# An LSTM layer in four sweeps: four exact projections continued in the bank of their coarse tile, a planned order of products and copies, and the x remainders moved to GpSimd

## What was changed

Four full tiles, gates 5 and 7 of half 1 and 5 and 6 of half 0, no longer start anew: their bank still holds the coarse tile ("hi" products, with its first part of h0 in half 0), and only "lo" and "cross" are added to it. That makes 112 products after the first sixteen into 104. Four of them, the "lo" products of the two tiles of half 1, stand ahead of step 1. Which bank a tile uses, the order of the first products and of all others, how many a step takes, and which copy stands in which step on ScalarE and VectorE, are now tables. The remainders x_lo = x - x_hi are computed on GpSimd instead of VectorE, at the head of its list for half 1 and after the parts of h0 for half 0. The remainders wh_lo are made in four pieces of 512 elements instead of eight of 256. The warm-up matmuls on ones are 6 instead of 20 ahead of the first product and 4 instead of 8 ahead of step 1, and the three in step 1 are gone. GpSimd's zeroing covers only the first four columns of each state.

```diff
-WARM_UP = 20
-BRIDGE = (3, 8)
+WARM_UP = 6
+BRIDGE = (3, 4)
...
-WLO_PIECES = 8
-WLO_AT = 4
+WLO_PIECES = 4
...
-PRODUCTS = [(tile, kind, k) for tile in range(REGIONS, len(TILES)) for kind in (("hi", "lo", "cross") if TILES[tile][2] else ("hi",))
-            for k in range(BLOCKS)]
-STEP_PRODUCTS = [0,0]+[4]*4+[7]*9+[6]*5+[3]
...
+FIRST_ORDER = (0, 1, 5, 6, 7, 2, 3, 4)
+COARSE = [(1, r, False) for r in FIRST_ORDER] + [(0, r, False) for r in range(REGIONS)]
+FULL = [(1, r, True) for r in (5, 7, 0, 1, 2, 3, 4, 6)] + [(0, r, True) for r in (5, 6, 0, 1, 2, 3, 4, 7)]
+NUMBER = {tile: n + 1 for kind in (COARSE, FULL) for n, tile in enumerate(kind)}
+
+BANK_USERS = {
+    3: [(1, 3, False), (0, 1, False), (0, 4, False), (1, 0, True), (1, 3, True), (0, 0, True), (0, 7, True)],
+    4: [(1, 4, False), (0, 2, False), (0, 5, False), (0, 5, True), (0, 3, True)],
+    5: [(1, 5, False), (1, 5, True), (0, 6, False), (0, 6, True), (0, 4, True)],
+    6: [(1, 6, False), (0, 0, False), (0, 3, False), (0, 7, False), (1, 1, True), (1, 4, True), (0, 1, True)],
+    7: [(1, 7, False), (1, 7, True), (1, 2, True), (1, 6, True), (0, 2, True)],
+}
+BANK_OF = {tile: bank for bank, tiles in BANK_USERS.items() for tile in tiles}
+BANK_OF.update({(1, r, False): r for r in range(GATE_BANKS)})
+TILE_BEFORE = {after: tile for tiles in BANK_USERS.values() for tile, after in zip(tiles, tiles[1:])}
+KEPT = {after for after, tile in TILE_BEFORE.items() if after[2] and tile == (after[0], after[1], False)}
+
+
+def kinds_of(tile):
+    return ("lo", "cross") if tile in KEPT else ("hi", "lo", "cross") if tile[2] else ("hi",)
+
+
+def products(tile, *kinds):
+    return [(tile, kind, k) for kind in kinds or kinds_of(tile) for k in range(BLOCKS)]
+
+
+AHEAD = products((1, 5, True), "lo") + products((1, 7, True), "lo")
+PRODUCTS = products((1, 5, True), "cross")
+for r in range(3):
+    PRODUCTS += products((0, r, False))
+PRODUCTS += products((1, 7, True), "cross")
+for r in range(3, REGIONS):
+    PRODUCTS += products((0, r, False))
+PRODUCTS += products((1, 0, True)) + products((0, 5, True), "lo") + products((1, 1, True)) + products((0, 6, True), "lo")
+for r in (2, 3, 4):
+    PRODUCTS += products((1, r, True))
+PRODUCTS += products((0, 5, True), "cross") + products((1, 6, True)) + products((0, 6, True), "cross")
+for r in (0, 1, 2, 3, 4, 7):
+    PRODUCTS += products((0, r, True))
+STEP_PRODUCTS = [0, 2, 6, 2, 4, 4, 5, 5, 5, 3, 5, 5, 5, 5, 6, 6, 6, 7, 7, 6, 6]
+assert sum(STEP_PRODUCTS) == len(PRODUCTS), (sum(STEP_PRODUCTS), len(PRODUCTS))
...
-COPIES = {"act": [(0, WHOLE), (1, WHOLE), (4, FEW), (2, WHOLE), (5, FEW), (7, FEW), (6, REST_OF_HALF), (5, REST_OF_HALF), (3, REST_OF_HALF)],
-          "dve": [(3, FEW), (6, FEW), (7, REST_OF_HALF), (4, REST_OF_HALF)]}
-
-
-FIRST_PRODUCTS = [(0, tile) for tile in range(5)] + [(1, 0), (1, 1), (1, 2), (0, 5), (1, 3), (0, 6), (1, 4), (0, 7), (1, 5), (1, 6), (1, 7)]
-LATER_COARSE = [tile for tile in range(REGIONS, len(TILES)) if not TILES[tile][2]]
-for tile in LATER_COARSE:
-    COPIES["act" if NUMBER[tile] % 2 else "dve"].append((tile, WHOLE))
-COARSE_FROM = {1: (range(REGIONS), FEW), HALF // 2: (range(REGIONS), REST_OF_HALF), HALF: (LATER_COARSE, WHOLE)}
+COPIES = {"act": [((1, 1, False), WHOLE), ((1, 5, False), WHOLE), ((1, 6, False), WHOLE), ((1, 7, False), WHOLE), ((1, 2, False), WHOLE),
+                  ((1, 3, False), FEW), ((1, 3, False), REST_OF_HALF)] + [((0, r, False), WHOLE) for r in (0, 2, 3, 5, 7)],
+          "dve": [((1, 0, False), WHOLE), ((1, 4, False), FEW), ((1, 4, False), REST_OF_HALF)]
+                 + [((0, r, False), WHOLE) for r in (1, 4, 6)]}
+FIRST_PRODUCTS = ([(0, (1, r, False)) for r in (0, 1, 5, 6, 7)]
+                  + [(k, (1, r, False)) for k, r in ((1, 0), (1, 1), (1, 5), (0, 2), (1, 6), (0, 3), (1, 7), (0, 4), (1, 2), (1, 3), (1, 4))])
+COARSE_FROM = {1: (COARSE[:REGIONS], FEW), HALF // 2: (COARSE[:REGIONS], REST_OF_HALF), HALF: (COARSE[REGIONS:], WHOLE)}
+
+ACT_COPIES = {1: (1, 3, REST_OF_HALF), 3: (0, 0, WHOLE), 4: (0, 2, WHOLE), 5: (0, 3, WHOLE), 6: (0, 5, WHOLE), 7: (0, 7, WHOLE)}
+DVE_COPIES = {1: (1, 4, REST_OF_HALF), 3: (0, 1, WHOLE), 5: (0, 4, WHOLE), 6: (0, 6, WHOLE)}
+ACT_CUTS = {2: 1, 8: 1, 9: 1, 10: 1, 12: 1, 13: 1, 14: 1, 15: 1, 16: 1, 17: 1, 18: 1, 19: 1, 20: 2, 21: 2}
+DVE_RESTS = {4: 1, 9: 1, 10: 1, 11: 1, 13: 1, 14: 1, 15: 1, 16: 1, 17: 1, 18: 1, 19: 1, 20: 1, 21: 2, 22: 2}
+EYE_AT = 11
+WLO_AT = (2, 7, 8, 12)
...
+            def rest_x(half, k):
+
+                pool.wait_ge(s_xhi[half][k], 1)
+                nc.gpsimd.tensor_tensor(x_lo[:, k, places(half)], x_sb[:, places(half), k], x_hi[:, k, places(half)].bitcast(F32),
+                                        ALU.subtract).then_inc(s_xlo[half], 1)
+
+            rest_x(1, 0)
+            rest_x(1, 1)
...
+            rest_x(0, 0)
+            rest_x(0, 1)
...
             first_gate(sig_if[:, 0, 0], R_IFG[0][0], ACT.Sigmoid).then_inc(s_sig_if[0], 1)
-            cut_coarse(0, WHOLE)
+            cut_coarse(1, 1, WHOLE)
+            first_gate(tanh_g[:, 1], R_IFG[1][2], ACT.Tanh).then_inc(s_tanh_g[1], 1)
+            cut_coarse(1, 5, WHOLE)
+            first_gate(sig_o[:, 0], R_O[0], ACT.Sigmoid)
+            cut_coarse(1, 6, WHOLE)
+            first_gate(sig_o[:, 1], R_O[1], ACT.Sigmoid).then_inc(s_sig_o, 1)
+            cut_coarse(1, 7, WHOLE)
             first_gate(tanh_g[:, 0], R_IFG[0][2], ACT.Tanh).then_inc(s_tanh_g[0], 1)
-            cut_coarse(1, WHOLE)
             first_gate(sig_if[:, 1, 0], R_IFG[1][0], ACT.Sigmoid).then_inc(s_sig_if[1], 1)
-            first_gate(tanh_g[:, 1], R_IFG[1][2], ACT.Tanh).then_inc(s_tanh_g[1], 1)
-            first_gate(sig_o[:, 0], R_O[0], ACT.Sigmoid)
-            first_gate(sig_o[:, 1], R_O[1], ACT.Sigmoid).then_inc(s_sig_o, 1)
-            cut_coarse(4, FEW)
-            cut_coarse(2, WHOLE)
+            cut_coarse(1, 2, WHOLE)
+            cut_coarse(1, 3, FEW)
             for m in range(BLOCKS):
                 act.wait_ge(s_c[m], 1)
                 nc.scalar.activation(tanh_c[:, m], own(c, m), ACT.Tanh).then_inc(s_tanh_c[m], 1)
-            cut_coarse(5, FEW)
-            cut_coarse(7, FEW)
...
-                before = tile - TILE_BANKS if tile >= REGIONS + TILE_BANKS else GATE_BANKS + tile % TILE_BANKS
-                if TILES[before][2]:
+                before = TILE_BEFORE[tile]
...
+                if kind == kinds_of(tile)[0] and k == 0:
+                    take_bank(tile)
...
-                        done = initial(tile, ((PARTS, wh_hi), (PARTS - 1, wh_lo)))
+                        done = initial(tile, ((wh_hi, range(tile in KEPT, PARTS)), (wh_lo, range(PARTS - 1))))
...
-                        pe.wait_ge(s_tanh_g[0], t + 1)
-                        keep_warm(BRIDGE[0])
...
+            for tile, kind, k in AHEAD:
+                project(tile, kind, k)
+            coarse_copied(pe, ((1, TOP_BANK, False), (1, 0, False)), WHOLE)
...
+                    if t in DVE_COPIES:
+                        copy_coarse(*DVE_COPIES[t])
                     if t == 1:
-                        copy_coarse(7, REST_OF_HALF)
                         dve.wait_ge(s_x[0], 16)
                         nc.vector.tensor_copy(x_hi[:, 0, places(0)], x_sb[:, places(0), 0]).then_inc(s_xhi[0][0], 1)
-                    if t == 2:
-                        copy_coarse(4, REST_OF_HALF)
-                        rest_x(0, 0)
-                    if t == 3:
-                        rest_x(0, 1)
-                    if WLO_AT <= t < WLO_AT + WLO_PIECES:
-                        rest_wh(t - WLO_AT)
-                    for tile in tiles_done(t, full=False):
-                        if (tile, WHOLE) in COPIES["dve"]:
-                            copy_coarse(tile, WHOLE)
-                    for tile in tiles_done(t - 1, full=True):
+                    if t in WLO_AT:
+                        rest_wh(WLO_AT.index(t))
+                    for tile in full_tiles_at(DVE_RESTS, t):
...
-            rest_x(1, 0)
-            rest_x(1, 1)
-            largest(0, 0)
-            largest(0, 1)
-            largest(1, 0)
-            dve.wait_ge(s_zero, 5)
-            first_c(0)
-            largest(1, 1)
+            dve.wait_ge(s_bias, 16)
+            dve.wait_ge(s_sig_if[0], 1)
+            copy_coarse(1, 0, WHOLE)
+            for k in range(BLOCKS):
+                for part in range(2):
+                    largest(k, part)
             dve.wait_ge(s_wmax, W_PIECES + 1)
             nc.vector.tensor_reduce(w_max[:, :], w_max_of[:, :], AX_X, ALU.max).then_inc(s_wmax, 1)
             dve.wait_ge(s_wmax, W_PIECES + 2)
             nc.vector.tensor_scalar(row_pow2[:, :].bitcast(I32), w_max[:, :].bitcast(I32), EXPONENT, None,
                                     ALU.bitwise_and).then_inc(s_wmax, 1)
-            first_c(1)
+            dve.wait_ge(s_zero, 5)
+            first_c(0)
             dve.wait_ge(s_row, 1)
```

(101 more changed lines are left out.)

## The program it belongs to

```python
xW = jnp.einsum('ntd,dg->ntg', x, Wx) + b          # x: (32, 256, 256), Wx: (256, 1024)
def step(carry, xw_t):
    prev_h, prev_c = carry
    a = xw_t + prev_h @ Wh                         # Wh: (256, 1024)
    i = sigmoid(a[:, :H]); f = sigmoid(a[:, H:2*H])
    o = sigmoid(a[:, 2*H:3*H]); g = tanh(a[:, 3*H:])
    next_c = f * prev_c + i * g
    next_h = o * tanh(next_c)
    return (next_h, next_c), next_h
_, hs = scan(step, (h0, zeros), swapaxes(xW, 0, 1))
return x + swapaxes(hs, 0, 1)                                      # float32
```

## The kernel as it stood

| | |
|---|---|
| time, median of 3 runs | 165.29 us (165.12 to 165.32) |
| profiled execution, its own time | 164.28 us |
| its span, slowest core | 162.5 us (cores 159.9 to 162.5) |
| mean granted TensorE clock of the cores | 0.980 to 1.000 |
| TensorE matmul busy | 149.4 us (92%), 2556 matmuls |
| VectorE busy | 115.0 us (71%) |
| ScalarE busy | 93.7 us (58%) |
| GpSimd busy | 17.5 us (11%) |
| TensorE's share of the chain that ended last | 84% |

### Profiler output for the unedited kernel

The page is one execution under the profiler, slowest core; times in us unless marked ns, Lnnn a source line. Parts: engine busy times, 40 slices in busy tenths (PEclk is TensorE's granted clock), DMA queues, the critical chain, the costliest instruction groups (busy, mean ns, idle before and its releaser), DMA issues.

```text
span 162.5 us, 6534 instructions; the slowest of 8 cores (159.9 to 162.5 us)
## 1 busy us (share of the span) xinstructions
PE 149.4 (92%) x2556; PEld 126.1 (78%) x2558; DVE 115.0 (71%) x584; ACT 93.7 (58%) x448; POOL 17.5 (11%) x35
## 2 busy tenths in 40 slices
PE   6289978899999999999899999999999999999970
PEld 2035546568787777789899999999999999999970
DVE  1149679998998978776857666666666676867775
ACT  3030868778778776765655655655654554554550
POOL 6056140000000000000000000000011122122121
PEclk9999999999999999999999999999999999999997
DMA  3898000000000000000000000000000020100110
GB/s 65 187 269 277 12 4 4 0 4 0 0 4 2 4 0 0 6 4 0 6 0 4 4 4 0 4 8 0 4 4 4 2 71 4 65 6 4 71 48 17
DMA packets 2485, 4.75 MB, mean 29 GB/s; under 512 B 528, under 2 KB 1040, under 8 KB 2448
## 3 DMA queue, kind: packets, MB, share of 16 engines
q1 hardware_dynamic: 2448, 4.27, 9.4%
HBM read 3.22 MB, written 1.05 MB: 26 GB/s over the span
## 4 chain that ended last, share of the span: by engine, by line
PE 84%; DVE 8%; issue 5%; ACT 2%; DVEq 0%
PE psum L617 38%; PE psum L605 20%; PE psum L536 17%; PE psum L529 7%; DVE xw_coarse L723 2%; PE psum L560 1%; DVE prod L803 1%; DVE prod L798 1%; ACT sig_if L465 1%; ACT tanh_c L474 1%; DVE x_lo L728 1%; DVE c L809 1%; DVE h_hat L758 1%; DVE ones L716 0%; DVE verdict L943 0%
## 5 line engine op out<-in xcount | busy, mean ns | idle before, releaser
L617 PE MATMUL psum<-h_hat,wh_hi 128*128 128x64 f16 x880 | 56.2, 193 | 1.0 <-DVE h_hat L758 1.0
L465 ACT ACTIVATE sig_if<-psum 128x128 f32<-128x128 f32 x110 | 30.9, 281 | 33.8 <-PE psum L617 33.6
L617 PEld LDWEIGHTS psum<-h_hat,wh_hi 128*128 128x128 f16 x880 | 40.6, 97 | 2.4 <-DVE h_hat L758 1.8
L617 PE MATMUL psum<-h_hat,wh_lo 128*128 128x64 f16 x576 | 42.4, 192 | 0.0
L798 DVE TENSOR_TENSOR prod<-sig_if,c 128x64 f32<-128x64 f32 x110 | 24.6, 224 | 25.0 <-ACT sig_if L465 25.0
L605 PE MATMUL psum<-xw_hi,eye_scaled 128*128 128x192 f32 (+1 forms) x108 | 34.9, 324 | 0.7 <-ACT tanh_g L467 0.7
L474 ACT ACTIVATE tanh_c<-c 128x64 f32<-128x64 f32 x110 | 22.2, 248 | 17.4 <-DVE c L809 17.4
L617 PEld LDWEIGHTS psum<-h_hat,wh_lo 128*128 128x128 f16 x576 | 31.0, 97 | 0.0
L605 PE MATMUL psum<-xw_lo,eye_scaled 128*128 128x192 f32 (+1 forms) x108 | 29.4, 273 | 0.0
L467 ACT ACTIVATE tanh_g<-psum 128x64 f32<-128x64 f32 x110 | 25.5, 232 | 0.0
L803 DVE TENSOR_TENSOR prod<-sig_if,tanh_g 128x64 f32<-128x64 f32 x110 | 24.0, 218 | 0.0
(11 more groups left out here) (82 smaller groups left out, 164.1 us busy)
## 6 DMA issues: line engine op xcount, KB each, us to landing
wx_raw<-Wx SPq DMA_DIRECT2D x2, 512.0 KB, 8.1
x_sb<-x SPq DMA_DIRECT2D x2, 512.0 KB, 8.1
wh_raw<-Wh SPq DMA_DIRECT2D x4, 256.0 KB, 8.1
y<-y_sb SPq DMA_DIRECT2D x3, 256.0 KB, 2.5
y<-y_sb SPq DMA_DIRECT2D x1, 128.0 KB, 1.9
y<-y_sb SPq DMA_DIRECT2D x2, 64.0 KB, 1.7
eye_sb<-eye SPq DMA_DIRECT2D x1, 64.0 KB, 7.5
bias_sb<-bias SPq DMA_DIRECT2D x1, 4.0 KB, 8.1
```

The lines of the kernel that those rows point to most:

```text
L465: nc.scalar.activation(sig_if[:, m].rearrange("p f c -> p (f c)"), gate_psum(s, m)[:, 0:2 * COLS], ACT.Sigmoid, scale=unscale).then_inc(s_ ...
L617: done = nc.tensor.matmul(gate_psum(s, bank)[:, at * COLS:(at + 1) * COLS], weights[:, k, r], state[:, k, first:first + COLS], start=False ...
```

## Expected

VectorE and the scale of Wh were taken to bound the start, TensorE about 35 us to step 20. Terms 1.8 + 2.0 - 0.4 = 3.4 us, shaded to 3.2, gave 162.1 us, range 160.3 to 164.8.

## On the chip

Run time stayed within half a per cent, up by 0.44%.

| | before | after |
|---|---|---|
| time, median of 20 runs each | 165.11 us | 165.56 us |
| ratio to before (95% interval) | | 1.0044 (1.0024 to 1.0064) |
| profiled execution, its own time | 164.28 us | 164.48 us |
| matmuls, TensorE busy | 2556, 149.4 us | 2524, 147.1 us |
| TensorE's share of the chain that ended last | 84% | 62% |

A forecast was written before the change was run, and what follows sets the result against it.

The forecast's parts named there:

- the sum: Whole kernel: 1.8 us ahead of step 1, 2.0 in the steps, less 0.4 at steps 20 and 21: 3.4 us.
- its sentence on the other side: First steps: slower matmuls and VectorE slowed by GpSimd's remainders lengthen several steps' loop by 0.5 us or more; slower 0.10.
- the 3.44 us of VectorE's two remainders of half 1: Ahead of step 1: remainders x_lo hold VectorE from 11.90 to 15.34 us, before the maxima.
- the rival that the prediction named: First steps: fewer warm-up matmuls slow TensorE's rate, GpSimd's remainders slow VectorE; about 166.3 us; chance of slower 0.10.
- The entry: Ahead of step 1: it starts about 1.8 us earlier, with the landing of Wh as the bound.
- an earlier scale of Wh: Ahead of step 1: maxima no longer wait behind the first gates, so the scale comes earlier; 1.3 us.
- the second term: End of the entry: the coarse copy that the first injection waits for last is gone; 0.5 us.
- The steps: About 35 us to step 20: fewer products and warm-up matmuls save 3.5 us, 1.5 becomes waiting, 2.0 remain.
- the loop of 2.14 us: Steps with two to five products: they fall under the engines' loop of 2.14 us, so about 1.5 us becomes waiting.
- the return at the end: Steps 20 and 21: three products more in step 20 and two cuts in each step give back 0.4 us.

## Looking back

### Why the prediction was wrong

The prediction was 162.1 us, 3.2 us faster. Measured was 165.56 us against 165.11, a ratio of 1.0044: 0.44% slower.

**The main cause is the part that the sum left out: GpSimd's x_lo for half 0 stops VectorE in step 1.** GpSimd reaches these two instructions, 1.3 us each, just when the step's loop runs through VectorE. Two products of 64 columns, 0.22 us alone, then took 1.30 and 1.31 us each, and step 1 went from 2.14 to 4.38 us: +2.24 us on the path that sets the end. With these two remainders alone put back on VectorE, step 1 took 2.45 us and the kernel came out at 0.9968 of before (0.9931 to 1.0005). So 1.93 of the 2.24 us are theirs; for the other 0.31 no cause is shown. With nothing but x_lo moved to GpSimd, the kernel before went to 1.0183 (1.0097 to 1.0269), its step 1 to 4.31 us. The prediction treated the move as work taken off VectorE; it named a slower VectorE only in its sentence on the other side, with half a microsecond for several steps, where it was over two in one. The move did take work off VectorE as well: steps 2 and 3, which held these remainders, fell from 5.00 to 4.28 us together. The sum had no term for this 0.72 us either.

The trace of the kernel before already held the sign. The prediction read the 3.44 us of VectorE's two remainders of half 1 as their own length. Of the four x_lo instructions on VectorE, all of one shape, three took 0.68 to 0.69 us and one 2.84 us, namely the second of half 1, from 12.50 to 15.34 us (2.83 to 2.86 us on each of the eight cores), while GpSimd's remainder of the weights (wx_lo) ran until 14.79 (the tile's view, then a line of the timeline, slowest core before):

```profile
L728 DVE TENSOR_TENSOR x_lo<-x_sb,x_hi x4: 681/684/2836, 11.9 to 29.7; 128x512 fp32r<-128x512 f32 x4
```

```profile
12.33 2.46 POOL L397 TENSOR_TENSOR wx_lo<-wx_raw,wx_hi 128x1024 fp32r<-128x1024 f32 x1 [1.96 <-ACT wx_hi L495]
```

The Trainium skill, SBUF — State Buffer, "Who interferes with whom", says that VectorE and GpSimd share a port pair, that this pair is an exclusive lock, that a VectorE tensor_tensor with both inputs in SBUF contends with GpSimd's reads, and that the order of issue decides which of the two is blocked. The traces agree: the products' ends fall 0.08 us behind the ends of GpSimd's instructions, and with each remainder cut into eight pieces the same products took 0.31 and 0.35 us. It says too that a VectorE instruction with at most one SBUF input, outside its two-port modes, does not contend with GpSimd, and this is also seen: on core 3 after, four maxima of one input each took 2.46 us together, 0.62 each, while GpSimd was busy with wx_lo. The next instruction there with two inputs took 1.38 us, and ended 0.08 us after GpSimd's; on the slowest core, where it began while GpSimd was idle, it took 0.22 (VectorE of core 3, then GpSimd's row of the same stretch):

```profile
12.76 2.46 DVE L897 TENSOR_REDUCE w_max_of<-wh_raw 128x1 f32<-128x512 f32 x4
...
15.55 1.38 DVE L904 TENSOR_TENSOR c<-sig_if,tanh_g 128x64 f32<-128x64 f32 x1
```

```profile
12.13 4.71 POOL L430 TENSOR_TENSOR wx_lo<-wx_raw,wx_hi 128x1024 fp32r<-128x1024 f32 x2
```

**The clock, the other half of the rival that the prediction named, was real but not the cause.** The granted clock was 0.5 for a stretch from about 20 us on four of the eight cores. Core 1 kept 1.00 there and its step 1 took 4.32 us all the same, against 4.45 to 4.47 on those four, and with every warm-up matmul back it took 4.37 us. A lowered clock rather comes behind the stall: it fell there on 13 of 24 cores of the three kernels with the stall and on none of the 24 of the three without. With TensorE busy for 2.31 of 4 us around step 1, core 0 after got 0.57 in the stretch behind it (part of it at the level of 0.5), and took 10.5 us for steps 4 to 8 where the other cores took 9.2.

```profile
24.00:28.00 4.00, 2.31 (x28) 1.36 (x27) 3.62 (x14) 2.39 (x11) 1.05 (x1) 1.00 0.02 6
28.00:32.00 4.00, 4.00 (x44) 2.94 (x44) 2.73 (x11) 2.35 (x10) 0.00 (x0) 0.57 0.00 0
```

**The entry: right in kind, too large.** Forecast was 1.8 us: 1.3 for an earlier scale of Wh and 0.5 for a copy gone from its end. From the landing of Wh to step 1 it was 7.33 us before and 6.09 after, 1.24 us less. The scale is the term that was too large: from the landing to the scale it was 3.4 us before and 2.6 after (median of the cores), 0.8 us less. From the scale to the first recurrent matmul it was 2.4 and 1.8 us, so the second term was about right. The maxima now wait for Wh itself (2.73 us idle), so nothing more could be gained ahead of it. The gain hangs on fewer warm-up matmuls: with all of them back the whole stretch took 7.99 us.

**The steps: the loop of 2.14 us was right, the return at the end was mis-sized by 1.6 us, the second step that failed.** The prediction took 2.0 us net from fewer products, after waiting, and gave back 0.4 at steps 20 and 21. The first of these held: steps 4 to 14 gained 2.25 us, and ten of the twelve steps from 2 to 14 ran at exactly 2.14 us, the length of the loop. But steps 14 to 20 lost 0.57 and 20 to 24 lost 1.46, together 2.03 where 0.4 stood. So even with the two remainders back on VectorE and the stall gone, the kernel was only 0.3% faster than before, where the forecast was 2%. Two things make up the 2.03 us. TensorE has more to do late: one product more in step 17, one and the ten small products of h0 in step 18, three in step 20 (4.21 instead of 3.54 us). And VectorE makes two xw_lo in each of steps 21 and 22, which now set those steps, 2.96 instead of 2.64 us each. The chain of waits of the slowest core after:

```profile
70.04 1.46 PE psum L574 x6
...
75.83 1.17 DVE xw_lo L775 x2
77.00 0.07 issue
...
78.79 1.33 DVE xw_lo L775 x2
80.12 0.09 issue
80.21 0.44 PE psum L643 x2
```

Before, the chain of this stretch ran through TensorE and, for 0.4 us of some steps, ScalarE; VectorE was nowhere on it:

```profile
73.94 0.44 PE psum L617 x14
74.38 0.02 issue
74.40 0.28 ACT sig_if L465
74.68 0.12 ACT tanh_g L467
74.80 0.04 issue
74.84 0.47 PE psum L605 x2
```

The kernel before with only x_lo moved kept its own late steps (15.85 us for 14 to 20, 11.52 for 20 to 24), and the kernel after with x_lo put back, with x_lo in pieces or with all warm-up matmuls had the late steps of the kernel after (16.4 and 12.8 to 13.0 us), so this belongs to the new tables and not to x_lo. How it divides between TensorE and VectorE is read from the chain; no run changed one of the tables alone.

The parts add up to -1.24 + 2.24 - 2.97 + 0.57 + 1.46 - 0.05 = +0.01 us. The medians of many executions differ by 0.45 us and the ratio stands for 0.7. What stays open is that difference: the parts are medians of cores in one execution each, the slowest core decides the time, and a core whose clock falls after the stall loses more (1.3 us in steps 4 to 8 of the kernel after, 1.1 to 1.2 us in those of the one with all warm-up matmuls). How often that core is the slowest was not measured.

### What to carry to other kernels

Before work goes to GpSimd, look at what VectorE does at that moment: if it runs instructions with two SBUF inputs on the critical loop, each can wait for a whole GpSimd instruction, so cost the move by the length of the GpSimd instruction and not by its engine's idle time. An instruction of VectorE that takes several times as long as others of its shape, beside a busy GpSimd, is the sign to look for in the trace before the change (2.84 us against 0.68 here). Place the work where VectorE is off the path, or cut it into short pieces; that gave back only 0.74 of the 2.24 us here, as the pieces took twice as long in all. When a table of work per step is made lighter, find the shortest step that the loop allows, and count what the table puts into the last steps on every engine, not only on the one that was the bound.

### What the runs showed of the hardware that was not expected

- A VectorE product of 64 columns went from 0.22 to 1.30 us beside a GpSimd subtraction of 512 columns, and to 0.31 to 0.35 us beside subtractions of 64 columns; one-input maxima beside GpSimd kept 0.62 us.
- Stretches of 4 us around the stall, in which TensorE still was busy for 2.3 to 2.8 us at full clock (1.00), were followed by stretches with a mean granted clock of 0.57 to 0.70, a part of them at the level of 0.5 (1.2 GHz). It was so with few warm-up matmuls (0.57) and with all of them (0.70).
- Twenty warm-up matmuls ahead of the first product, with eight ahead of step 1, cost more than they gave: the same kernel took 7.99 us from the landing of Wh to step 1 with them and 6.09 us with six and four, though the granted clock of one of its cores was 0.5 from 7.6 to 14.4 us, through its first products.
